# Eight expert products of a mixture layer as products of rounded parts, instead of three

**Profiler page.** One profiled execution on the slowest core, in us unless ns is written; L12 is line 12 of the kernel. 1 busy time (PEld: TensorE's weight loads), 2 busy tenths in 40 slices (PEclk: granted clock), 3 DMA queues, 4 the chain that ended last, 5 costly groups with the idle time before them and its releaser, 6 DMA issues. The chain is left out here.

```text
span 1467.7 us, 39515 instructions
## 1 busy us (share of the span) xinstructions
PE 1359.2 (93%) x16185; PEld 978.7 (67%) x16188; DVE 1019.4 (69%) x2424; ACT 864.3 (59%) x1405; POOL 569.2 (39%) x743
## 2 busy tenths in 40 slices
PE   8999989999989999999999999988999888859997
PEld 5677656666656768678687776755555554438997
DVE  4577777766776556566564554686789999657796
ACT  1355666666656566554655656455557777537674
POOL 4146775532241111242322311341234544433666
PEclk9799999999989999999999999999999999879999
DMA  8588887756342303301011020143777544024451
GB/s 157 89 149 180 148 169 116 133 112 89 48 71 26 46 3 59 46 10 45 3 45 45 2 52 4 51 106 95 122 182 126 96 83 82 24 77 176 143 194 53
DMA packets 100290, 126.80 MB, mean 86 GB/s; under 512 B 7900, under 2 KB 90099, under 8 KB 97552
## 3 DMA queue, kind: packets, MB, share of 16 engines
q1 hardware_dynamic: 96496, 118.84, 40.0%
q0 software_dynamic: 2032, 4.24, 0.9%
q10 hardware_dynamic: 1584, 1.20, 0.3%
HBM read 51.10 MB, written 9.51 MB: 41 GB/s over the span
## 5 line engine op out<-in xcount | busy, mean ns | idle before, releaser
L1027 ACT ACTIVATE probs<-eslot 128x1024 f32<-128x1024 f32 x188 | 192.5, 1024 | 102.1 <-PE eslot L740 101.0
L1606 POOL TENSOR_SCALAR_AFFINE_SELECT probs<-probs 128x512 f32<-128x512 f32 x128 | 82.7, 647 | 305.6 <-ACT probs L1025 305.2
L711 PE MATMUL mslot<-stack 48*128 48x256 f32 (+2 forms) x1110 | 166.4, 335 | 15.1 <-DVE mx L1269 6.9
L711 PEld LDWEIGHTS mslot<-stack 48*128 48x128 f32 (+1 forms) x1110 | 99.3, 189 | 103.3 <-issue 74.2
L1269 DVE TENSOR_REDUCE mx<-mslot 128x4 f32<-128x1024 f32 x88 | 107.5, 1222 | 72.3 <-PE mslot L711 70.9
L1252 DVE TENSOR_REDUCE mx_blocks<-mslot 128x3 f32<-128x384 f32 x214 | 114.8, 554 | 57.6 <-PE mslot L711 43.9
L1025 ACT ACTIVATE probs<-eslot 128x512 f32<-128x512 f32 (+1 forms) x256 | 111.6, 490 | 46.7 <-PE eslot L740 44.2
L1539 POOL TENSOR_SCALAR ave<-amv 128x2 f32<-128x2 f32 x64 | 23.5, 367 | 289.9 <-DVE amv L1170 249.5
L740 PE MATMUL eslot<-stack 50*128 50x256 f32 (+1 forms) x1264 | 126.6, 277 | 8.7 <-ACT probs L1027 3.4
L755 PE MATMUL bank<-probs,v 128*32 128x256 f32 (+1 forms) x2048 | 124.4, 361 | 1.7 <-POOL probs L1606 1.0
L549 PE MATMUL bank<-slot_rows_sb,l 128*32 128x256 f32 x2048 | 113.8, 380 | 0.0
(11 more groups left out here) (297 smaller groups left out, 3606.8 us busy)
## 6 DMA issues: line engine op xcount, KB each, us to landing
stack<-split SPq DMA_DIRECT2D x192, 256.0 KB
w<-in_w SPq DMA_DIRECT2D x16, 1024.0 KB, 6.1
stack<-split SPq DMA_DIRECT2D x96, 128.0 KB
slot_rows_sb<-in_proj SPq DMA_DIRECT2D x15, 256.0 KB, 4.9
slot_rows<-hTf SPq DMA_DIRECT2D x4, 650.0 KB, 5.0
slot_rows_sb<-slot_rows SPq DMA_DIRECT2D x4, 650.0 KB, 5.2
expert_rows<-slot_rows SPq DMA_DIRECT2D x8, 260.0 KB, 2.8
hT<-in_xT SPq DMA_DIRECT2D x8, 256.0 KB, 9.7
```

Of the source, the lines that this page charges most:

```text
L711: mm = pe.matmul(ps[:, first:first + m], queries(u, h, k)[:, qt * P:(qt + 1) * P], keys(u, h, k)[:, 0:m], start=clear, stop=clear or qt == ...
L1027: e = act.activation(PR[:, k, :, :, :].rearrange("p a k q -> p (a k q)"), ps[:, :, :, :].rearrange("p a k q -> p (a k q)"), ACT.Exp, scale ...
L1606: pool.affine_select(diagonal, diagonal, [[0, 2 * TT], [1, P]], ALU.is_ge, 0.0, base=0, channel_multiplier=-1)\
```

**Old kernel.**

| | us |
|---|---|
| median of the timed runs | 1470.98 |
| profiled execution | 1469.47 |
| its span | 1467.7 |
| TensorE busy, matmuls (weight loads) | 1359.2 (978.7) |
| VectorE busy | 1019.4 |
| ScalarE busy | 864.3 |
| GpSimd busy | 569.2 |

**Task.**

```python
def _L0_ffn_ref(...):          # layer 2 of 5
    ...
    xf = _rms(x, n2_w).reshape(-1, C)             # C = 256
    ...
    o0 = _gelu(xf @ e0_up.T) @ e0_down.T          # hidden size 512
    o1 = jax.nn.silu(xf @ e1_w1.T) * (xf @ e1_w2.T) @ e1_down.T
    o2 = _gelu(_gelu(_gelu(xf @ e2_l1.T) @ e2_l2.T) @ e2_l3.T) @ e2_l4.T
    o3 = _gelu(_gelu(xf @ e3_down.T) @ e3_up.T) @ e3_out.T
    moe = wts[:, 0:1] * o0 + wts[:, 1:2] * o1 + wts[:, 2:3] * o2 + wts[:, 3:4] * o3
    moe = moe.reshape(B, T, C).at[:, :, :M].set(0.0)
    return x + moe
```

**Change tried.** The products e0, e2b, e2c, e3a and e3b also become products of parts; only the downs stay plain. There is no room in SBUF for all high and low tiles at once. So during layer 1 ScalarE makes the high tile and VectorE the low one of each of the five weights, and both are written to DRAM tensors. In layer 2 they are read back before each use into tiles that two of them share (e2b with e2c, e0 with e3b); only the low tile of e3a stays. The activations are split too: each hidden result that feeds a parted product gets a rounded copy on ScalarE and a remainder on GpSimd. The low tile of the layer's input now takes the place of the input itself, once the gate's product has read it. The order of the experts in the slots is another one. Cut to its core:

```diff
-EXPERT_TILES = 8
+EXPERT_TILES = 7
...
+PARTED_EXPERTS = ("e2a", "e0", "e2b", "e1a", "e1b", "e3a", "e3b", "e2c")
+PREPARED = {"e2c": 8 * 9 + 3, "e2b": 8 * 10 + 7, "e3b": 8 * 11 + 7, "e0": 8 * 12 + 4, "e3a": 8 * 12 + 7}
+FETCHED = {"e3b": 31, "e3a": 31, "e2c": 32, "e0": 35, "e2b": 36}
...
-         "scaled": 26, "Tf": 27, "gate": 28, "e0": 29, "e2a": 30, "route": 30, "down0": 31, "e3a": 31, "e2b": 32,
-         "e3b": 32, "e2c": 33, "down3": 34, "e1a": 35, "e1b": 35, "down2": 35, "down1": 36, "normf": 39},
+         "scaled": 26, "Tf": 27, "gate": 28, "e2a": 29, "route": 30, "e0": 30, "e2b": 31, "down0": 31, "e1a": 32,
+         "e1b": 32, "e3a": 33, "down1": 33, "e3b": 34, "e2c": 35, "down3": 36, "down2": 37, "normf": 40},
...
+        if 2 * B <= u < 3 * B:
+            for n, (kind, after) in enumerate(FETCHED.items()):
+                if u + 1 < 3 * B or kind not in ("e0", "e2b"):
+                    put(at(after), OTHER, "fetch", u, n)
+        if u == B:
+            for n, slot in enumerate(PREPARED.values()):
+                put(slot, OTHER, "prepare", u, n)
+                put(slot + 2, OTHER, "keep", u, n)
+            put(PREPARED["e2c"] + 4, OTHER, "second layer", u, 0)
...
-        elif step in SPLIT_EXPERTS or (step == "Tf" and not columns):
+        elif step in PARTED_EXPERTS or (step == "Tf" and not columns):
...
-    HTF_PARTS = sb("hTf_parts", [P, 2, CC, S], F32R)
+    HID_HIGH = sb("hidden_high", [P, 4, S], F32R)
     UP_HIGH = sb("up_high", [P, 2, 2, HID], F32R)
     HT = [sb(f"hT{k}", [P, CC, S]) for k in range(2)]
+    HTF_LOW = under("hTf_low", [P, CC, S])
...
+    EXPERT_FULL = {"e2a": l1, "e1a": up1a, "e1b": up1b, "e2c": l2[:, :, :], "e2b": l2[:, :, :], "e3b": up3, "e0": up0,
+                   "e3a": down3}
+    EXPERT_HIGH = {"e2a": UP_HIGH[:, 0, :, :], "e1a": UP_HIGH[:, 1, :, :], "e1b": probs_parts[:, 3, :, :],
+                   "e2b": wide_high[:, :, :], "e2c": wide_high[:, :, :], "e0": short_high, "e3b": short_high,
+                   "e3a": shared["down3_high"][:, :, :]}
+    MADE_HIGH = EXPERT_HIGH | {"e3b": wide(HID_HIGH[:, :, :]), "e3a": HID_HIGH[:, 0:2, :]}
     EXPERT_LOW = {"e2a": shared["w2_parts"][:, 0, :, :], "e1a": shared["w1_parts"][:, 1, :, :],
-                  "e1b": shared["hT_parts"][:, 3:5, :, :].rearrange("p a c s -> p a (c s)")}
+                  "e1b": shared["hT_parts"][:, 3:5, :, :].rearrange("p a c s -> p a (c s)"),
+                  "e2b": wide_low[:, :, :], "e2c": wide_low[:, :, :], "e0": short_low, "e3b": short_low,
+                  "e3a": shared["hT_parts"][:, 5, :, :]}
+    MADE_LOW = EXPERT_LOW | {"e3b": short_high}
+    KEPT = {kind: nc.dram_tensor("kept_" + kind, [2, P, *EXPERT_FULL[kind].shape[1:]], F32, kind="Internal").ap()
+            for kind in PREPARED}
...
-        def expert(kind, u, w, src, kc, halves=2):
-
+        def expert_parts(kind, u, src_high, src_low, kc=CC, halves=2):
+
+            if u == 2 * B and kind != "e3a" and kind != "e3b" and kind != "e2c":
+                pe.wait_ge(*dve_step.at("expert low", kind))
+            elif kind in PREPARED:
+                pe.wait_ge(*fetched[kind].at(u))
+            high, low = EXPERT_HIGH[kind], EXPERT_LOW[kind]
             for part in range(halves):
                 ps = bank(kind, u, part)
                 for j in range(2):
-                    o = (2 * part + j) * P
+                    at = slice((2 * part + j) * P, (2 * part + j + 1) * P)
                     for k in range(kc):
-                        mm = product(ps[:, j, :], w[:, k, o:o + P], src[:, k, :], start=k == 0, stop=k == kc - 1)
-                mm.then_inc(*bank_filled(kind, u, part))
-
-        def expert_parts(kind, u):
-
-            if u == 2 * B:
-                pe.wait_ge(*dve_step.at("expert low", kind))
-            full, high, low = EXPERT_FULL[kind], EXPERT_HIGH[kind], EXPERT_LOW[kind]
-            for part in range(2):
-                ps = bank(kind, u, part)
-                for j in range(2):
-                    at = slice((2 * part + j) * P, (2 * part + j + 1) * P)
-                    for k in range(CC):
-                        pe.matmul(ps[:, j, :], low[:, k, at], HTF_PARTS[:, 0, k, :], start=k == 0, stop=False)
-                        pe.matmul(ps[:, j, :], high[:, k, at], HTF_PARTS[:, 1, k, :], start=False, stop=False)
-                        mm = pe.matmul(ps[:, j, :], high[:, k, at], HTF_PARTS[:, 0, k, :], start=False, stop=k == CC - 1)
+                        pe.matmul(ps[:, j, :], low[:, k, at], src_high[:, k, :], start=k == 0, stop=False)
+                        pe.matmul(ps[:, j, :], high[:, k, at], src_low[:, k, :], start=False, stop=False)
+                        mm = pe.matmul(ps[:, j, :], high[:, k, at], src_high[:, k, :], start=False, stop=k == kc - 1)
...
-            elif step == "e0":
-                expert("e0", u, up0, HTF, 2)
             elif step == "e2a":
                 pe.wait_ge(*pool_step.at("hTf low", u))
-                expert_parts("e2a", u)
+                expert_parts("e2a", u, X_HIGH[u % B][:, :, 0:S], HTF_LOW)
+            elif step == "e0":
+                expert_parts("e0", u, X_HIGH[u % B][:, :, 0:S], HTF_LOW)
             elif step == "e2b":
-                pe.wait_ge(*act_read.at("e2a", u, 1))
-                expert("e2b", u, l2, HID_B, 4)
+                pe.wait_ge(*pool_step.at("hidden low", "e2a", u))
+                expert_parts("e2b", u, HID_HIGH, HID_B_PARTS, 4)
+            elif step == "e1a":
+                expert_parts("e1a", u, X_HIGH[u % B][:, :, 0:S], HTF_LOW)
+            elif step == "e1b":
+                expert_parts("e1b", u, X_HIGH[u % B][:, :, 0:S], HTF_LOW)
+            elif step == "e3a":
+                expert_parts("e3a", u, X_HIGH[u % B][:, :, 0:S], HTF_LOW, CC, 1)
+            elif step == "e3b":
+                pe.wait_ge(*pool_step.at("hidden low", "e3a", u))
+                expert_parts("e3b", u, HID_B_PARTS[:, 2:4, :], HID_B_PARTS[:, 0:2, :])
             elif step == "e2c":
-                pe.wait_ge(*act_read.at("e2b", u, 1))
-                expert("e2c", u, l3, HID_A, 4)
-            elif step == "e3a":
-                expert("e3a", u, down3, HTF, 2, 1)
-            elif step == "e3b":
-                pe.wait_ge(*act_read.at("e3a", u, 0))
-                expert("e3b", u, up3, HID_C, 2)
-            elif step == "e1a":
-                expert_parts("e1a", u)
-            elif step == "e1b":
-                expert_parts("e1b", u)
+                pe.wait_ge(*pool_step.at("hidden low", "e2b", u))
+                expert_parts("e2c", u, HID_HIGH, HID_C_LOW, 4)
...
+            elif step == "prepare":
+                kind = list(PREPARED)[n]
+                act.wait_ge(*prepared_in[kind].at())
+                if kind == "e2b":
+                    act.wait_ge(*kept["e2c"].at("kept"))
+                elif kind in ("e0", "e3a"):
+                    act.wait_ge(*kept["e3b"].at("kept"))
+                act.activation(MADE_HIGH[kind], EXPERT_FULL[kind], ACT.Copy).then_inc(*act_step("expert high", kind))
...
+            elif step == "e2a":
+                hidden("e2a", u, HID_B, ACT.Gelu, bank_filled.at("down", u - 1, 2) if u % B else None)
+                act.wait_ge(*act_read.at("e2a", u, 1))
+                act.wait_ge(*(bank_filled.at("e2c", u - 1, 1) if u % B else kept["e3a"].at("kept")))
+                act.activation(HID_HIGH[:, :, :], HID_B, ACT.Copy).then_inc(*act_step("hidden high", "e2a", u))
...
                 pool.wait_ge(*act_read.at("Tf", u))
-                pool.tensor_copy(HTF_PARTS[:, 0, :, :], HTF[:, :, :]).then_inc(*pool_step("hTf high", u))
+                pool.wait_ge(*dve_step.at("x added", u))
+                pool.tensor_copy(X_HIGH[b][:, :, 0:S], HTF[:, :, :]).then_inc(*pool_step("hTf high", u))
+            elif step == "gate":
                 pool.wait_ge(*pool_step.at("hTf high", u))
-                pool.tensor_tensor(HTF_PARTS[:, 1, :, :], HTF[:, :, :], HTF_PARTS[:, 0, :, :], ALU.subtract)\
+                pool.wait_ge(*bank_filled.at("gate", u))
+                pool.tensor_tensor(HTF_LOW[:, :, :], HTF[:, :, :], X_HIGH[b][:, :, 0:S], ALU.subtract)\
                     .then_inc(*pool_step("hTf low", u))
+            elif step in ("e2a", "e2b", "e3a"):
+                full, high, low = {"e2a": (HID_B, HID_HIGH[:, :, :], HID_B_PARTS), "e2b": (HID_C, HID_HIGH[:, :, :], HID_C_LOW),
+                                   "e3a": (HID_B[:, 0:2, :], HID_B_PARTS[:, 2:4, :], HID_B_PARTS[:, 0:2, :])}[step]
+                pool.wait_ge(*act_step.at("hidden high", step, u))
+                pool.tensor_tensor(low, full, high, ALU.subtract).then_inc(*pool_step("hidden low", step, u))
...
+            elif step == "keep":
+                kind = list(PREPARED)[n]
+                sp.wait_ge(*dve_step.at("expert low", kind))
+                sp.dma_start(KEPT[kind][0], MADE_HIGH[kind].bitcast(F32)).then_inc(*kept[kind]())
```

(117 more changed lines are left out.)

**Effect.** Run time went up by 0.52%.

The changed kernel took 1477.74 us, the median of 7 runs (1471.15 to 1481.86), beside 1465.18 us for the kernel before on the same chip (7 runs, 1464.27 to 1473.19). The ratio is 1.0052, with a 95% interval of 1.0029 to 1.0075: the change made the kernel slower, by half a per cent. So the two traces differ by 1.7 us where the timed ratio stands for about 8. They are read here for where time goes within the execution, not for the total.

The account below looks back on a forecast made before the run. TensorE, busy 40.00 of 40.00 us from 740 to 780 us, was taken as the bound. From 1471 us, 30 us of cheaper products came off and 7 us of costs (4 waits, 3 preparation) were added: 1448 us, range 1438 to 1464.

Parts of the forecast that it names:

- e3b: Layer 2, not a run: one of the five expert weights converted to products of parts, 8 of the 52 products per unit.
- The strongest danger: Layer 2: refetches delay attention's stack transfers, or GpSimd holds up the mixes, 5 us in each of eight units; then 1480 us.
- Preparing and keeping the parts: Layer 1, at DMA share 0.61 and TensorE 48.09 of 50.00 us busy: splitting and writing the weights' parts costs 3 us.
- TensorE is the bound in layer 2: Layer 2, 740 to 780 us: TensorE busy 40.00 of 40.00 us, so shortening its work shortens the kernel unless new waits appear.
- 416 products, 0.073 us each, 30 us: Layer 2's experts: 52 products per unit, 416 in all, each 0.073 us cheaper in parts, about 30 us less.
- 0.5 us of new wait a unit: Layer 2: parted products await ScalarE's rounded copy and GpSimd's remainder; 0.5 us of wait per unit, 4 us.
- GpSimd held up behind the remainders: Layer 2: GpSimd, blocked in order behind the remainders, holds up the mixes, 5 us in each of eight units; then 1480 us.
- refetches that delay the attention's transfers: Layer 2: refetching about 6.5 MB per unit delays the attention's stack transfers, 5 us in each of eight units; then 1480 us.

**Why the prediction was wrong.**

The prediction was 1448 us, a gain of 30 us by cheaper products less 7 us of costs (4 us of new waits in layer 2, 3 us for splitting five weights in layer 1 and writing their parts to DRAM). The strongest danger was seen in layer 2, in the refetches and in GpSimd. Measured were 1477.74 us and a ratio to before of 1.0052 (1.0029 to 1.0075).

**The main cause.** The preparation of the five weights in layer 1 takes all that layer 2 gains and more. With the splits and the reload left out (the kept tensors filled unsplit, later), the kernel took 1455.36 us, 22.4 us less than the changed kernel (by the ratios to before, 0.9883 against 1.0052, about 25). Most of the cause is not the amount of that work but where it stands: with every split, write and reload still done, at other slots, the kernel took 1459.96 us, 0.9925 of before (0.9897 to 0.9953), which by the ratios is some 19 us of the 25. In these traces the instructions of ScalarE and VectorE, and the transfers that SyncE issues, came out in program order, each behind the one before it. SyncE stood for 7.7 us in the wait for a finished write, ahead of a small transfer that TensorE's next scores needed, and TensorE idled 6.4 us. VectorE stood for ScalarE's 1.90 us copy and then subtracted for 2.29 us, just ahead of a unit's maxima, and TensorE idled up to 3.8 us. After both gaps its clock was at the lower of its two levels for a while: 16 matmuls in 1.93 us instead of 1.07. In parts: transfers and reload alone cost 7.5 us (1462.81), the splits alone 17.6 (1472.97), each against the 1455.36 us with neither.

**The step that failed: "Preparing and keeping the parts ... I count 3 us."** This is the term for splitting the five weights in layer 1 and writing their parts. It is the term that made the sum wrong: 3 us against 22 to 25 in the timed runs, and against 20.8 in the traces, by which the units of that stretch came late. I sized it by averages of one stretch, a DMA share of 0.61 and TensorE at 48.09 of 50.00 us busy, and asked whether the engines had room. They had. The question was which instruction of the same order stands behind the new one, and what waits for it. The figure was also taken from the wrong stretch, since the loss lies from 200 to 300 us and most of it before 280. The diff had the answer in two lines, a split one slot ahead of the turning of the maxima, and a wait for a write four slots behind the split.

**TensorE is the bound in layer 2, and shorter products shorten the kernel: right.** From the point at which unit 19's score maxima are turned to the same point of unit 27, which is the stretch of layer 2's experts, the trace went from 470.5 to 452.8 us, a gain of 17.7, with DMA at 0.45 instead of 0.15 of its engines' time. The traces of the other kernels with the changed layer 2 gained 16.2 to 17.7 us there.

**416 products, 0.073 us each, 30 us: right in kind, somewhat large.** In three units compared (from unit 21's maxima to unit 24's), TensorE's time outside its waits fell from 59.7 to 56.2 us a unit, 3.5 us where 0.073 x 52 is 3.8. Over the whole stretch it is less: the 17.7 us gained and the 7 us of new waits below make about 25. A product in parts took 0.365 us against 0.433. The Trainium skill's page "FP8 and Floating Point Precision" says under "TensorE Precision Notes" that a true float32 product takes four passes of the array. By that rule three single passes would be three quarters of the time. The trace does not have that but 0.84: each of the three matmuls starts 0.12 us behind the one before it, where a quarter of 0.433 is 0.108.

**0.5 us of new wait a unit: low.** Those three units have 1.4 us of TensorE's waits each, before 0.38. The largest is for GpSimd's normalised rows (0.73 us), then for the remainder of a hidden result (0.51). The second is the wait that I had named; the first is an older operation of GpSimd, whose busy time from 450 to 940 us went from 121.5 to 181.5 us. From 480 to 940 us TensorE's waits sum to 11.2 us, before to 4.1: some 7 us more where I had counted 4. How much of it GpSimd's order causes was not tested, so that part of the danger that I named, GpSimd held up behind the remainders, is neither shown nor excluded; it was not 5 us a unit.

**The other danger that I named, refetches that delay the attention's transfers: not seen.** TensorE's waits from 480 to 940 us hold none for a transfer, though 6.5 MB a unit are refetched. Such a transfer was held back, but in layer 1, and first of all by a wait that stood ahead of it: SyncE issued it some 4 us behind ScalarE's half.

**Left open.** The runs did not part the three moves (VectorE one slot behind ScalarE, no split right ahead of the maxima, the reload with room on both sides). Only the reload was moved alone, by four slots: 1472.25 us, and its wait went to ScalarE, since the reader was then too near. Nor is it parted how much of the 6.4 us gap is SyncE's wait and how much the 1 MB reload that was issued right ahead of the small transfer. Even with all moved, the kernel stayed at 1459.96 us, so the gain of about 12 us beside its own runs of before is half of the 23 us forecast. The changed kernel and the kernel without preparation were timed in different groups, which is why their distance is given as 22 to 25 us; the changed kernel's own runs scatter from 1471 to 1482. The kernel without preparation also had a lead of 7.4 us at its first unit that no run explains, and lost 5.1 us to its own copies.

**What to carry to other kernels.**

Work that is put into the idle time of an in-order engine is priced by the next instruction of that engine that something waits for, not by the engine's busy share: put a long operation behind such an instruction, and never let it wait in its engine's order for another engine's long operation. In a queue that issues transfers, a wait for a finished write belongs as late as its reader allows, with room on both sides, because everything issued after it stands as well. And a gap of the engine that sets the pace costs more than its length when its clock is lower after it.

**What the runs showed of the hardware.**

The granted clock was lower after such gaps, and I had not expected how much that adds. From 195 to 300 us it was 0.98 before, 0.92 in the changed kernel and 1.00 with the same work placed elsewhere. TensorE's waits from 197 to 303 us sum to 19.8 us in the changed kernel and to 3.9 before, 15.9 more, while the marks of units 8 to 12 moved by 20.8; the rest, about 5 us, fits the matmuls at the lower clock level after the gaps (16 of them in 1.93 us instead of 1.07); it is found by subtraction.

The DMA engines had more room than 142 GB/s at a share of 0.75 before, from 195 to 300 us, let one think: they moved 192 GB/s in this stretch at a share of 0.83 with the work moved, without a wait of TensorE for a transfer from 197 to 303 us.
